# Attention values in native fp32 on two column halves of TensorE

**Profile.** One profiled execution on the slowest core, in us unless ns is written; L12 is line 12 of the kernel. 1 busy time (PEld: TensorE's weight loads), 2 busy tenths in 40 slices (PEclk: granted clock), 3 DMA queues, 4 the chain that ended last, 5 costly groups with the idle time before them and its releaser, 6 DMA issues. The chain is left out here.

```text
span 3627.9 us, 45803 instructions
## 1 busy us (share of the span) xinstructions
PE 2912.7 (80%) x15443; PEld 2159.2 (60%) x15443; DVE 2134.5 (59%) x3892; ACT 1643.2 (45%) x3566; POOL 1117.3 (31%) x1141
## 2 busy tenths in 40 slices
PE   0405867999847995879999698779999899998898
PEld 0201226788745763434445687668788687886676
DVE  6104773688733114579997447753788547885533
ACT  0100012577602552556665436643777437774322
POOL 4777746356103433076664000000000000001210
PEclk9757998999967998989999699999999999999899
DMA  3105755533136994354442362215331053311322
GB/s 103 35 6 145 211 173 151 130 58 59 32 106 198 343 342 147 146 171 147 136 136 65 143 190 56 64 43 175 76 80 28 9 174 79 84 28 39 95 74 77
DMA packets 231419, 413.01 MB, mean 114 GB/s; under 512 B 48861, under 2 KB 146443, under 8 KB 227093
## 3 DMA queue, kind: packets, MB, share of 16 engines
q1 hardware_dynamic: 174532, 273.61, 25.6%
q0 software_dynamic: 56208, 136.40, 13.8%
q10 hardware_dynamic: 448, 0.08, 0.0%
HBM read 318.32 MB, written 95.47 MB: 114 GB/s over the span
## 5 line engine op out<-in xcount | busy, mean ns | idle before, releaser
L916 DVE TENSOR_TENSOR at_s<-at_pb,at_s 125x500 fp32r<-125x500 f32 (+1 forms) x864 | 482.6, 584 | 190.7 <-ACT at_s L829 190.2
L829 ACT ACTIVATE at_s<-at_pb 125x500 fp32r<-125x500 f32 (+1 forms) x864 | 447.9, 519 | 272.4 <-PE at_pb L746 269.8
L746 PE MATMUL at_pb<-ident,at_p 125*125 125x125 f32 x2880 | 477.9, 281 | 32.1 <-ACT at_p L844 14.3
L746 PEld LDWEIGHTS at_pb<-ident,at_p 125*125 125x125 f32 x2880 | 418.0, 190 | 128.2 <-DVE at_s L916 71.0
L763 PE MATMUL at_pb<-at_s,at_v 125*128 125x250 f32 x2880 | 483.9, 296 | 7.5 <-DVE t_t L928 3.9
L906 DVE TENSOR_REDUCE at_max<-at_pb 125x1 f32<-125x1250 f32 (+4 forms) x320 | 423.2, 1323 | 12.3 <-PE at_pb L731 7.6
L844 ACT ACTIVATE at_p<-at_pb,at_max 125x1250 f32<-125x1250 f32 (+4 forms) x320 | 382.6, 1196 | 29.8 <-DVE at_max L906 28.3
L763 PEld LDWEIGHTS at_pb<-at_s,at_v 125*128 125x128 f32 x2880 | 383.4, 191 | 14.0 <-DVE at_s L916 7.2
L1356 PE MATMUL so_ps<-g_got,g_hot 128*125 128x512 f32 x332 | 178.7, 637 | 201.6 <-DMA g_got<-support,g_edges 169.8
L708 PE MATMUL at_pb<-at_s,at_shared 128*128 128x500 f32 (+1 forms) x1152 | 230.4, 363 | 63.4 <-DVE at_shared L866 63.4
L672 POOL TENSOR_TENSOR s_t<-s_t,at_all 128x500 f32<-128x500 f32 (+1 forms) x36 | 45.2, 1255 | 753.2 <-DVE s_t L928 703.8
(11 more groups left out here) (303 smaller groups left out, 5478.2 us busy)
## 6 DMA issues: line engine op xcount, KB each, us to landing
w_ring<-in_L_ffn_w SPq DMA_DIRECT2D x128, 512.0 KB, 11.7
at_shared<-k_parts SPq DMA_DIRECT2D x64, 312.5 KB
ml_w<-in_mlp_w SPq DMA_DIRECT2D x64, 256.0 KB
k_parts<-at_shared SPq DMA_DIRECT2D x64, 250.0 KB, 3.3
q_parts<-at_shared SPq DMA_DIRECT2D x64, 250.0 KB, 3.2
h_edges<-em_both SPq DMA_DIRECT2D x11, 1024.0 KB, 4.4
g_h<-h_edges SPq DMA_DIRECT2D x11, 1024.0 KB, 5.7
at_shared<-q_parts SPq DMA_DIRECT2D x32, 312.5 KB
```

Of the source, the lines that this page charges most:

```text
L746: ins = pe.transpose(pturn[0:TN, g % 2, TN * (t % 4):TN * (t % 4) + TN], p[:, u % 2, TN * t:TN * t + TN], c.ident[0:TN, 0:TN])
L829: act.activation(p_hi[:, u // 2 % 2, 4 * n:4 * n + m, TN * (u % 2):TN * (u % 2) + TN], pturn[0:TN, g % 2, 0:TN * m].rearrange("p (a b) -> ...
L916: dve.tensor_tensor(p_lo[at], pturn[0:TN, g % 2, 0:TN * m].rearrange("p (a b) -> p a b", b=TN), p_hi[at].bitcast(F32), ALU.subtract).then_ ...
```

**Timings so far.**

| | before |
|---|---|
| median of three runs | 3633.51 us |
| the profiled execution's own time | 3629.61 us |
| its span in the profile | 3627.9 us |
| granted TensorE clock, mean | 0.918 |
| busy: TensorE / VectorE / ScalarE | 80% / 59% / 45% |
| starts of three exponentials in a row (L844), first attention | 746.25, 750.04, 754.11 us |
| scores' last piece starts in the same slots (L729, 226 columns) | 747.69, 751.47 us |
| maximum (L906) / exponential (L844) of 1250 columns, 700 to 1100 us | 1451 / 1301 ns, and 197 ns to read the sum |
| high copy (L829) / low part (L916) of 500 columns, same stretch | 591 / 667 ns |
| transposes (L746), value products (L763) | 2880 of each |

**Task.**

```python
def attend(q, k, v, causal):          # [8, 1250, 64] each
    logits = einsum("hqd,hkd->hqk", q, k) * 64 ** -0.5
    if causal: logits = where(tril, logits, -inf)
    return einsum("hqk,hkd->hqd", softmax(logits), v)
```

**Change tried.** The values are stored once, in fp32, and the weights are copied once, in fp32, to a tile of their own, instead of each being split in high and low parts. Of a unit's three groups of transposed weights ScalarE copies the first, VectorE the second, and the third is ScalarE's in units of even number and VectorE's in odd ones. The product with the values of a pair of units is ten native fp32 products (two to ten in the causal attention, with its shorter rows), even key tiles to partitions 0 to 63 of the result and odd ones to 64 to 127, each with a stationary tile of 64 columns; all ten stand in one stretch in odd slots, ahead of the last piece of the scores. The first group of transposes of odd units moves to the end of the slot before, ahead of the last piece of scores there. The output add comes one slot later. The maximum is one instruction, as it was.

```diff
--- before.py
+++ after.py
@@ -495,7 +495,7 @@
     with ExitStack() as ctx:
         new = lambda at: (lambda name, shape, dt=F32: at.enter_context(nc.sbuf_tensor(f"{name}_{nc.next_id()}", shape, dt)))
         sb = new(ctx)
-        v = sb("at_v", [TN, NT, HEADS, 2, HD], F32R)
+        v = sb("at_v", [TN, NT, HEADS, HD])
         front = [sb(f"at_q{h}", [128, N], F32R) for h in range(2)]
         k_hi_both = sb("at_kh", [128, 2, N], F32R)
         k_lo_both = sb("at_kl", [128, 2, N], F32R)
@@ -518,7 +518,7 @@
         bank = main.enter_context(nc.psum_tensor(f"at_pb_{nc.next_id()}", [128, 8, 512], F32))
         rows = lambda t, n: t.rearrange("p (k n) -> p k n", k=n)
-        p_hi, p_lo = (t[0:TN, :].rearrange("p (a t q) -> p a t q", a=2, t=NT) for t in (s_hi, s_lo))
+        p_t = sb("at_pt", [TN, 2, NT, 2 * TN])
         s_hi, s_lo = (rows(t[:, :], DC) for t in (s_hi, s_lo))
         p = rows(p_all[0:TN, :], 2)
         w_raw = p_all[:, 0:2048].rearrange("p (a k n) -> p a k n", a=2, k=DC)
@@ -573,14 +573,25 @@
         turns = [-(-n // 4) for n in keys]
         upto = lambda u: sum(turns[:u])
+        taken = [(u, n) for u in range(NU) for n in range(turns[u])]
+        by_act = lambda u, n: n == 0 or (n == 2 and u % 2 == 0)
+        act_by = lambda g: sum(1 for u, n in taken[:g] if by_act(u, n))
+        dve_by = lambda g: g - act_by(g)
+        def wait_taken(eng, g):
+            if act_by(g):
+                eng.wait_ge(act_took, act_by(g))
+            if dve_by(g):
+                eng.wait_ge(dve_took, dve_by(g))
...
@@ -741,30 +752,26 @@
                     g = upto(u) + n
                     if g >= 2:
-                        pe.wait_ge(lo_done, g - 1)
+                        wait_taken(pe, g - 1)
                     for t in range(4 * n, min(4 * n + 4, keys[u])):
                         ins = pe.transpose(pturn[0:TN, g % 2, TN * (t % 4):TN * (t % 4) + TN],
                                            p[:, u % 2, TN * t:TN * t + TN], c.ident[0:TN, 0:TN])
                     ins.then_inc(turned, 1)
-                def duo_sum(q, half, piece):
+                def duo_sum(q):
                     if not 0 <= q < NU // 2:
                         return
                     (j, h, _), u = units[2 * q], 2 * q + 1
-                    if half == 0 and piece == 0:
-                        pe.wait_ge(lo_done, upto(u + 1))
-                        if q >= 1:
-                            pe.wait_ge(added, q)
-                    src = (p_hi, p_lo)[half]
-                    cut = keys[u] * 7 // 10
-                    for t in (range(cut), range(cut, keys[u]))[piece]:
-                        ins = pe.matmul(pout[:, 0:2 * TN], v[:, t, 2 * j + h, :, :].rearrange("p a d -> p (a d)"),
-                                        src[:, q % 2, t, :], start=(half == 0 and t == 0),
-                                        stop=(half == 1 and t == keys[u] - 1))
-                    if half == 1 and piece == 1:
-                        ins.then_inc(pv_done, 1)
+                    wait_taken(pe, upto(u + 1))
+                    if q >= 1:
+                        pe.wait_ge(added, q)
+                    for t in range(keys[u]):
+                        side = 64 * (t % 2)
+                        ins = pe.matmul(pout[side:side + 64, 0:2 * TN], v[:, t, 2 * j + h, :], p_t[:, q % 2, t, :],
+                                        start=(t < 2), stop=(t >= keys[u] - 2))
+                    ins.then_inc(pv_done, 1)
                 pe.wait_ge(first_in, 16 * LOADS)
                 pe.wait_ge(low, len(items) - 3)
@@ -772,13 +779,16 @@
                     if s == 2:
                         pe.wait_ge(low, len(items))
-                    turn_part(s - 2, 0)
+                    if s % 2 == 0:
+                        turn_part(s - 2, 0)
                     score_part(s, 0)
                     turn_part(s - 2, 1)
-                    duo_sum((s - 4) // 2, s % 2, 0)
                     score_part(s, 1)
                     turn_part(s - 2, 2)
-                    duo_sum((s - 4) // 2, s % 2, 1)
+                    if s % 2 == 0:
+                        turn_part(s - 1, 0)
+                    else:
+                        duo_sum((s - 5) // 2)
                     score_part(s, 2)
             @block.scalar
@@ -807,7 +817,7 @@
                         split(ci + 1)
                     act.wait_ge(summed, x + 1)
                     if kind == "v":
-                        act.activation(v[:, 2 * n:2 * n + 2, 4 * j:4 * j + 4, 0, :],
+                        act.activation(v[:, 2 * n:2 * n + 2, 4 * j:4 * j + 4, :],
                                        bank[0:TN, (x + 6) % 8, :].rearrange("p (i h d) -> p i h d", i=2, h=4), ACT.Copy)\
                             .then_inc(high, 1)
                         continue
@@ -817,8 +827,8 @@
                     act.activation(ring[:, r, 0, 0:m], bank[:, (x + 6) % 8, 0:m], ACT.Identity,
                                    bias=bias[:, (0 if kind == "q" else 1), j:j + 1]).then_inc(high, 1)
-                def high_part(u, n):
-                    if not 0 <= u < NU or n >= turns[u]:
+                def take_part(u, n):
+                    if not 0 <= u < NU or n >= turns[u] or not by_act(u, n):
                         return
                     if u % 2 == 0 and n == 0 and u >= 4:
@@ -826,14 +836,13 @@
                     g = upto(u) + n
                     act.wait_ge(turned, g + 1)
                     m = min(4, keys[u] - 4 * n)
-                    act.activation(p_hi[:, u // 2 % 2, 4 * n:4 * n + m, TN * (u % 2):TN * (u % 2) + TN],
+                    act.activation(p_t[:, u // 2 % 2, 4 * n:4 * n + m, TN * (u % 2):TN * (u % 2) + TN],
                                    pturn[0:TN, g % 2, 0:TN * m].rearrange("p (a b) -> p a b", b=TN),
-                                   ACT.Copy).then_inc(hi_done, 1)
+                                   ACT.Copy).then_inc(act_took, 1)
                 act.wait_ge(w_low, len(parts))
-                for s in range(NU + 4):
-                    high_part(s - 2, 0)
-                    high_part(s - 2, 1)
+                for s in range(NU + 5):
+                    take_part(s - 2, 0)
                     if 1 <= s <= NU:
                         t = s - 1
                         act.wait_ge(max_ready, t + 1)
@@ -843,9 +852,9 @@
                         w = TN * keys[t]
                         act.activation(p[:, t % 2, 0:w], score[t % 2][0:TN, 0:w], ACT.Exp,
                                        bias=neg_max[:, t:t + 1], accum_out=total[:, t:t + 1]).then_inc(exp_done, 1)
-                    high_part(s - 2, 2)
-                    if s >= 5 and s % 2 == 1:
-                        q = (s - 5) // 2
+                    take_part(s - 2, 2)
+                    if s >= 6 and s % 2 == 0:
+                        q = (s - 6) // 2
                         act.wait_ge(pv_done, q + 1)
                         if q >= 2:
@@ -882,9 +891,7 @@
                         split(ci + 1)
                     dve.wait_ge(high, x + 1)
                     if kind == "v":
-                        to = lambda f: v[:, 2 * n:2 * n + 2, 4 * j:4 * j + 4, f, :]
-                        dve.tensor_tensor(to(1), bank[0:TN, (x + 6) % 8, :].rearrange("p (i h d) -> p i h d", i=2, h=4),
-                                          to(0).bitcast(F32), ALU.subtract).then_inc(low, 1)
+                        dve.engine_nop().then_inc(low, 1)
                         continue
                     r, m = rank[x] % RINGS, CHUNKS[n][1] - CHUNKS[n][0]
                     dve.scalar_tensor_tensor(ring[:, r, 1, 0:m], bank[:, (x + 6) % 8, 0:m],
@@ -893,36 +900,42 @@
                 if save is not None:
                     dve.wait_ge(saved, 16)
-                for s in range(NU + 4):
+                def whole_max(u):
+                    w = TN * keys[u]
+                    dve.wait_ge(scored, u + 1)
+                    if causal:
+                        m = TN * (2 - u % 2)
+                        late = score[u % 2][0:TN, w - m:w]
+                        dve.tensor_tensor(late, late, c.causal[:, 0:m], ALU.add).then_inc(masked, 1)
+                        dve.wait_ge(masked, u + 1)
+                    dve.tensor_reduce(neg_max[:, u:u + 1], score[u % 2][0:TN, 0:w], AX, ALU.max, negate=True)\
+                        .then_inc(max_ready, 1)
+                def take_part(u, n):
+                    if not 0 <= u < NU or n >= turns[u] or by_act(u, n):
+                        return
+                    g = upto(u) + n
+                    dve.wait_ge(turned, g + 1)
+                    if u % 2 == 0 and u >= 4:
+                        dve.wait_ge(pv_done, u // 2 - 1)
+                    m = min(4, keys[u] - 4 * n)
+                    dve.tensor_copy(p_t[:, u // 2 % 2, 4 * n:4 * n + m, TN * (u % 2):TN * (u % 2) + TN],
+                                    pturn[0:TN, g % 2, 0:TN * m].rearrange("p (a b) -> p a b", b=TN)).then_inc(dve_took, 1)
```

(33 more changed lines are left out.)

**Outcome.** New time over old: 1.0225, so slower.

The kernel became slower: 3712.53 us (median of eight runs, 3708.46 to 3720.18) against 3631.28 us before (eight runs on the same chips), ratio 1.0225 with a 95% interval of 1.0214 to 1.0237. The profiled execution has a span of 3712.1 us, against 3627.9.

The account below looks back on a forecast made before the run. The prediction took a chain through three engines, none full, to bound the attention loop; 3633.5 less 32 us in the full attentions and 10 in the causal one gave 3592 us, range 3562 to 3675.

Parts of the forecast that it names:

- What bounds the loop, a chain through three engines and no full engine: Attention loop: no engine is full; last scores, maximum and exponential wait for each other, 4.07 or 3.79 us between exponentials.
- The gain of 0.27 us a pair, 32 us in the full attentions: Every second slot: exponential no longer waits for ScalarE's second weight copy; 0.27 us over 120 pairs, 32 us.
- Native fp32 costs twice that per column: TensorE's product with the values: fp32r takes 0.13 us per 250 columns, native fp32 about 0.25 us.
- If the two column halves run at the same time: Stretch of ten products ahead of every second slot's last scores: with halves overlapping it takes 1.3 us and fits.
- strongest way to the other side: Full attentions: halves in turn, stretch 2.5 us, 50 us lost over 120 pairs, total 3674 us; slower by over 0.2%: 0.33.
- The causal attention may give 10 us: Causal attention: with its shorter VectorE queue it may gain 10 us, an estimate.
- The value copies of the projection: Projection: the value copies lie behind TensorE, so changing them gains nothing.

**Why the prediction was wrong.**

The forecast was 3592 us, 41 us faster; measured were 3712.5 us, 81 slower. **The main cause is that a native fp32 product takes 0.44 us and not 0.25, so that the block of ten products in front of every second unit's last scores lasts 2.26 us and not 1.3 us; the second, as large, is that in short rows of the causal attention this block stands behind the wait it should fill.** With half of the products left out, so that the block had about the forecast length, the kernel took 3619.6 us; with the block moved ahead of the wait in short rows alone it took 3681.2 us, and the causal attention got back 29 of its 40 us.

- **What bounds the loop, a chain through three engines and no full engine: right.** Scores, maximum and exponential wait for each other. That VectorE was relieved (busy 2134.5 us before, 1874.3 after) did not shorten the chain: its idle time ahead of the maximum grew from 12 to 229 us.
- **The gain of 0.27 us a pair, 32 us in the full attentions: right in kind, somewhat low.** The exponential lost its wait behind ScalarE's second copy: before it started 0.31 us after its maximum had ended in every second slot, after the change 0.03. With half of the products the three full attentions took 881.7 us against 925.4 before, 44 us less or 0.36 us a pair; that kernel also has five products less a pair, so 0.36 is not the gain of the change alone.
- **"Native fp32 costs twice that per column": the step that failed.** It was taken from 121.4 us busy over a count of 256, which the prediction read as 256 products of 512 columns. The count is of instructions, and a native fp32 product is two: that row has 64 experts times 2 products, 128 products. A product of 512 columns took 0.95 us on average, not 0.47. The change showed it as well, with 2880 instructions for 1440 products. With all products on one half of the array ten of them took 4.37 us, 0.437 each, 3.4 times the 0.129 us of the fp32r product that it replaced. Ten of those against twenty at 0.129 are 4.4 against 2.6 us.
- **"If the two column halves run at the same time": they do.** Putting the products of both halves on one took the block from 2.26 to 4.37 us and the kernel from 3712.5 to 4004.0 us. The Trainium skill, in TensorEngine Tiling (Array Packing), Key Properties, says that different tiles can load weights and multiply in parallel; by that rule, the trace agrees, with a factor of 1.93. The prediction's strongest way to the other side named the wrong reason, halves that run in turn, but a block of 2.5 us, near the measured 2.26, and its loss in the full attentions, 50 us, is near the measured 40: that is luck, since halves in turn would have made the block 4.4 us.
- **How it lost time there.** The last scores started at 754.19 us with the exponential over at 753.35, 0.8 us late in every second slot. The prediction gave the block 1.9 us until the exponential ends; it had 1.42 (from 751.93), enough for a block of 1.3 us but not for one of 2.26. Between the kernel with half of the products and the change lie 28 us in each full attention, 0.72 us a pair.
- **"The causal attention may give 10 us": wrong, it lost 40.** The estimate looked at VectorE's queue and not at the order of the pieces. Rows of at most 500 columns have two pieces of scores, and in odd slots TensorE waits for the exponential in front of the second, then multiplies, and only then transposes; the next exponential, whose maximum was long there, stands behind ScalarE's copy of these transposes. A pair of 250 columns took 6.4 us instead of 4.4, both at a granted clock of 1.00. The old number format in the new order took 278.1 us for this attention, the new format in the old order 248.6 us, the change 280.5 us: it is the order. Moving the block ahead of the wait gave 251.9 us.
- **What remains open.** TensorE's granted clock in the causal attention was 0.95 before and 0.85 after, 0.93 with the block ahead of the wait and 0.90 with the add earlier. From 2239.2 to 2245.6 us after the change it was 1.00 (2.4 GHz), TensorE being busy for 4.33 of the 6.4 us, and from 2252.6 to 2259.6 us it was 0.50 (1.2 GHz). In the pair of 6.4 us the order costs 2 us at the full clock, so the half clock is not the whole loss. Nor does the clock set the order of the runs: the causal attention took 278.1 us at 0.90 with the old format in the new order, 264.7 us at 0.90 with the add earlier, and 274.1 us at 0.83 with half of the products. How much of the 40 us is the half clock was not measured. With the block moved the causal attention stays 12 us above before, 7 of them in rows of 250 columns and 3 in rows of 750; why was not followed up.
- **The value copies of the projection** brought no gain, as forecast: from the last maximum of the first attention to the first of the causal one, where they lie, are 1181.2 us before and 1182.7 after.

**What to carry to other kernels.**

Before a product is priced from a group of the profile, compare its count with the number of products in the program: here one native fp32 product was two instructions, and the mean per instruction made the format look twice as cheap as it was. Work that is gathered into one block on an in-order engine has to end before the wait in front of it would have ended anyway; measure the block against that gap (here 2.26 us against 753.35 - 751.93 = 1.42 us), and check for each row length which piece of the loop is the one that waits, since a block behind the wait fills nothing and delays all that follows. When engines off the critical chain are relieved, only the links that they held up come back: 260 us less work on VectorE and 183 us less on ScalarE took away a wait of about 0.3 us a pair, 32 us in the three full attentions.

**What the runs showed of the hardware.**

- Two products on the two column halves of TensorE overlap almost fully in native fp32: ten products of 250 columns with 64 stationary columns in 2.26 us, on one half in 4.37 us. Each product is two instructions in the trace; on one half it took 0.437 us, where an fp32r product of 250 columns with 128 stationary ones took 0.129.
- Divided into parts of three and two products the same ten took 3.1 us: a product without a partner takes the 0.44 us of a pair.
- Behind each block on the column halves the next weight load, for the whole array, comes after 0.38 us without one, put down to the engine's own issue, after blocks of four, six and twenty instructions alike (first attention, granted clock 0.99). The Trainium skill, in TensorEngine Tiling (Array Packing), Key Properties, says that changing the tiling mode drains the engine; the trace agrees with a gap there. Its price is smaller than the gap: 2.26 us for five rounds of 0.437 us leave 0.08 us, 0.57 us for one round leave 0.13.
